# Rotary products of a local-attention layer: two full-width VectorE products in source order, halves swapped in GpSimd's sums, with new instruction orders

## The chip, the cores and the metric

The kernel runs on the 8 cores of one Trainium2 chip, one sequence of the batch to each core, with no traffic between cores. The metric is the device time in microseconds of the slowest core. All arithmetic is float32; products that need it are done in a high and a low part (`fp32r`).

## The reference, cut to what matters

Each core computes one sequence of 512 tokens with 128 features. In order: a two-stage long convolution (by Fourier products) with gates; a two-layer transformer with local attention and a gated feed-forward; a one-head attention over the whole sequence; and a layer of eight experts with two chosen per token. The change touches the two-layer transformer, in its rotary embedding. For 8 heads of 64 features:

```
def rotate_half(x):
    x1, x2 = jnp.split(x, 2, axis=-1)
    return jnp.concatenate([-x2, x1], axis=-1)
...
h = shift_token(x)
q, k, v = jnp.split(h @ wqkv, 3, axis=-1)
q = l2norm(q) * qs
k = l2norm(k) * ksc
q = q * cos * scale + rotate_half(q) * sin * scale
k = k * cos / scale + rotate_half(k) * sin / scale
o = local_attention(q, k, v)          # windows of 64, own and previous
x = x + o @ wo
```

## The kernel before, in words

The sequence is cut into four tiles of 128 tokens, taken in two pairs. Work is cut into stages, and a unit is one stage at one key. A name such as `rope.0.2.1` in this document is the stage `rope` at layer 0, tile 2, operand 1; operand 1 is k, 0 is q and 2 is v. Each engine walks through an order of units that is written out by hand in `PROGRAM`; keys of a stage always come in the same sequence, so the order text holds only the stage names. In TensorE's order the digits behind a name are the PSUM banks. Semaphores tie the engines together: a unit waits until its inputs are there and until its bank has been read by whoever had it before. There is no other scheduler: an engine that waits holds up all units behind it.

One `attention` layer goes as follows. `xT` transposes the rows of a pair, ScalarE copies them (`hT_hi`), and VectorE makes their low part (`hT_lo`). `qkv` multiplies a tile by the weights in three passes, lines 491, 492 and 494, of which the last needs the low part. ScalarE squares q and k (`sq`, line 863). VectorE sums the squares (`ssq`, line 1146) and makes the rotary products (`rope`). ScalarE makes the reciprocal norm in three small steps (`rn`, lines 873 to 878). GpSimd adds the two rotary products (`rsum`, line 1397) and multiplies by the norm (`kr`, line 1403). TensorE transposes (`qkt`, line 626), ScalarE copies. Then come `sim` (lines 633 and 648), `mx`, `ex` (line 913), `pt`, `av` (line 672), `nrm`, `ot`, `wo`, and for each pair the feed-forward with `sh`, `fl`, `fT`, `w1` and `w2`.

The rotary unit makes two arrays from the PSUM product `o`: `t2`, which holds the rotated halves times the sine table, and `t1`, which holds `o` times the cosine table. The helper `tt` at line 1014 issues all such VectorE instructions, so the profile files them under that line. The sine table in SBUF is `rope_s` for layer 0 and overlies `pack_rope` for layer 1; `t2` overlies `pack_dft`, and `t1` overlies `pack_filters` in one place of its ring.

```
tt(t2[g][:, n, :, 0:H], o[:, :, H:DH], wide(rope_s[l][:, t, n, 0:H], H), ALU.mult)
tt(t2[g][:, n, :, H:DH], o[:, :, 0:H], wide(rope_s[l][:, t, n, H:DH], H), ALU.mult).then_inc(sem["rot"], 1)
tt(t1[g4][:, n, :, :], o, wide(rope_c[l][:, t, n, :], DH), ALU.mult).then_inc(sem["rot"], 1)
```

GpSimd waits until both increments of `rot` are there and adds `t2` into `t1` in one instruction of 512 columns. There are 16 such units, 8 in each layer.

The convolution ahead of the layers goes through `hyT`, `hyV`, `hyG`, `spec`, `cvA`, `cvB`, `cvC`, `cvI` and `hyO`. `hyG` (lines 557 and 560) makes the gates of one half of the sequence; `cvA` (line 581) needs the tables of `pack_dft`; `cvB` (lines 589 to 595) needs a VectorE product of `cvA`'s result and a copy of `spec`'s (line 569).

`warm` units (line 521) are pairs of matmuls on a tile of zeros which nobody reads. There are 72 of them, and they stand in TensorE's order where it would otherwise wait. `split` units make the high and low part of a block of weights, the high part on ScalarE (line 826) and the low part on GpSimd (line 1360); `masks` is a pair of copies on ScalarE. ScalarE loads a function table (line 813) when it changes between the exponential set and the gelu set.

## Time and profile before

| what | value |
|---|---|
| runs, us | 175.39, 177.46, 189.53 |
| median, us | 177.46 |
| profiled execution, span of the slowest core, us | 172.9 |
| spans of the eight cores, us | 171.9 to 172.9 |
| granted TensorE clock, mean of a core | 0.998 to 1.000 |
| busy: TensorE, VectorE, ScalarE, GpSimd, us | 160.8, 119.5, 111.8, 69.6 |

The span goes from the first to the last instruction of a core. The time of a run also holds what lies around it: the fastest of the three runs is 175.39 - 172.9 = 2.5 us above the span of the profiled execution. TensorE's busy time holds the `warm` units, 144 matmuls.

### The profile page before, as it was taken

Reading aid. Unit: us, or ns where it says so; the run is one execution under the profiler, and the core shown is the slowest. Engines: PE = TensorE matmul, PEld = TensorE weight load, DVE = VectorE, ACT = ScalarE, POOL = GpSimd, SP = SyncE. Lnnn points to the kernel's source line nnn. Section 1 sums busy time; section 2 is a strip of 40 time slices with the busy share of each in tenths; the row PEclk is TensorE's granted clock in tenths of the full one; section 3 lists DMA queues with packets and bytes.
Section 4 is the critical chain, followed back from the end, with each engine's and each line's share of the span. In section 5 each row is a group of like instructions: output and inputs, shape, how many; then the busy total and the mean of one; then the engine's idle time right before and its main releaser. Section 6 shows DMA issues by size and latency. Waiting matters only on the chain.

```text
span 172.7 us, 4332 instructions; the slowest of 8 cores (171.9 to 172.9 us)
## 1 busy us (share of the span) xinstructions
...
## 2 busy tenths in 40 slices
...
DMA packets 3814, 11.38 MB, mean 66 GB/s; under 512 B 465, under 2 KB 1746, under 8 KB 3410
## 3 DMA queue, kind: packets, MB, share of 16 engines
...
q10 hardware_dynamic: 418, 0.33, 0.8%
q8 instruction: 12, 0.20, 0.5%
q14 instruction: 8, 0.07, 0.1%
HBM read 8.99 MB, written 0.26 MB: 54 GB/s over the span
## 4 chain that ended last, share of the span: by engine, by line
PE 59%; DVE 13%; DMA 10%; ACT 9%; issue 3%; POOL 2%; SPq 1%; DVEq 0%; ACTq 0%
DMA pack_attn<-in_attn 10%; PE ps L792 9%; PE ps L687 4%; PE ps L672 4%; PE ps L648 4%; PE ps L501 4%; PE ps L498 4%; PE ps L658 4%; PE ps L499 4%; PE ps L626 3%; PE ps L724 3%; ACT spectra L913 3%; PE ps L633 2%; PE ps L494 2%; PE ps L680 2%
## 5 line engine op out<-in xcount | busy, mean ns | idle before, releaser
L521 PE MATMUL ps<-still 128*128 128x256 f32 x144 | 24.7, 316 | 1.5 <-DVE qT L1007 1.5
L521 PEld LDWEIGHTS ps<-still 128*128 128x128 f32 x144 | 20.7, 212 | 1.6 <-DVE qT L1007 1.5
L1365 POOL TENSOR_TENSOR rs<-rs,neg_half 128x2 f32<-128x2 f32 x8 | 5.5, 694 | 35.2 <-DVE rs L1014 35.1
L991 ACT ACTIVATE pack_experts<-ps,pack_experts 128x256 f32<-128x256 f32 x32 | 12.6, 475 | 8.9 <-PE ps L501 6.7
L913 ACT ACTIVATE spectra<-ps,peak 128x128 f32<-128x128 f32 x64 | 18.2, 399 | 0.2
L792 PE MATMUL ps<-pack_experts 128*128 128x128 f32 x128 | 16.1, 276 | 0.0
L792 PEld LDWEIGHTS ps<-pack_experts 128*128 128x128 f32 x128 | 15.2, 192 | 0.7 <-issue 0.5
L1403 POOL TENSOR_TENSOR t<-t,ss 128x512 f32<-128x512 f32 x12 | 12.4, 1040 | 5.9 <-ACT ss L878 5.7
L1360 POOL TENSOR_TENSOR wqkv_lo<-pack_attn,wqkv_hi 128x512 fp32r<-128x512 f32 x6 | 7.6, 1275 | 15.1 <-ACT wqkv_hi L826 15.1
L1180 DVE TENSOR_REDUCE peak<-ps 128x4 f32<-128x512 f32 x16 | 10.6, 683 | 4.0 <-PE ps L648 4.0
L1146 DVE TENSOR_REDUCE ss<-sq 128x8 f32<-128x512 f32 x16 | 10.7, 677 | 0.7 <-ACT sq L863 0.6
L491 PE MATMUL ps<-wqkv_hi,hT_hi 128*128 128x512 f32 x24 | 10.5, 437 | 0.6 <-ACT hT_hi L850 0.6
L1332 DVE SCALAR_TENSOR_TENSOR x<-ps,lg,x 128x128 f32<-128x128 f32 x32 | 9.7, 345 | 1.9 <-PE ps L792 1.2
L813 ACT ACT_TABLE_LOAD x7 | 9.0, 1283 | 2.5 <-issue 2.4
L863 ACT ACTIVATE sq<-ps 128x512 f32<-128x512 f32 x16 | 9.5, 598 | 1.7 <-PE ps L494 1.5
L494 PE MATMUL ps<-wqkv_hi,hT_lo 128*128 128x512 f32 x24 | 9.8, 409 | 0.4 <-DVE hT_lo L1014 0.3
L1397 POOL TENSOR_TENSOR t<-t 128x512 f32<-128x512 f32 x8 | 10.2, 1280 | 0.0
L658 PE MATMUL ps<-pack_permute,spectra 128*128 128x128 f32 x64 | 9.7, 277 | 0.3 <-ACT spectra L913 0.2
L498 PE MATMUL ps<-zT_hi,e_w_hi 128*128 128x256 f32 x32 | 9.7, 304 | 0.0
L648 PEld LDWEIGHTS ps<-arena,qT 64*64 64x64 f32 x256 | 6.9, 133 | 3.2 <-ACT qT L901 2.5
L492 PE MATMUL ps<-wqkv_lo,hT_hi 128*128 128x512 f32 x24 | 9.5, 395 | 0.0
L923 ACT COPY pT<-ps 128x512 f32<-128x512 f32 x16 | 9.0, 635 | 0.6 <-PE ps L658 0.6
...
## 6 DMA issues: line engine op xcount, KB each, us to landing
...
```

The lines of the kernel that those rows point to most:

```text
L491: mm(o, acts[0], weights[0], start=True, stop=False)
L494: return mm(o, acts[1], weights[0], start=False, stop=True)
L498: mm(o, weights[0], acts[0], start=True, stop=False)
L521: last = mm(o[:, 0:CP], still[:, 0:P], still[:, 0:CP], start=True, stop=True)
L648: last = mm(o[par][q, j * FRAME:j * FRAME + n_keys], qT[ring(stage, key)][d, j, q], keys, start=False, stop=j == HEADS // 2 - 1)
L658: last = tr(o[:, j * P:(j + 1) * P], src[:, par, j, :], ident)
L792: last = mm(o[:, n * D:(n + 1) * D], eh[ring("exA", key, 4)][:, c, n * P:(n + 1) * P], w["e_w2"][:, e, c, :], start=c == 0, stop=c == EH / ...
L913: last = activation(pr[g][:, par, j, :], o[:, j * FRAME:(j + 1) * FRAME], ACT.Exp, bias=peak[:, g, par, j:j + 1])
L991: activation(eh[ring("exA", key, 4)][:, c, :], bank(stage, key, "h")[:, c * CP:(c + 1) * CP], ACT.Relu, bias=w["e_b1"][:, e, c:c + 1]).the ...
L1146: v.reduce_sum(ss[:, g4, 0, of_heads], sq[:, of_heads, :], AX).then_inc(sem["ss"], 1)
L1180: v.tensor_reduce(peak[:, g, par, :], bank("sim", (l, t), par).rearrange("p (j k) -> p j k", k=FRAME), AX, ALU.max, negate=True).then_inc( ...
L1403: g_.tensor_tensor(t1[g4][:, n, :, :], t1[g4][:, n, :, :], ss[:, g4, 2, of_heads].unsqueeze(2).to_broadcast([P, HEADS, DH]), ALU.mult).the ...
```

## The change

The sine table is stored with its halves exchanged in sign, so that each element of `o` is multiplied by the factor that it will need in the other half. VectorE then makes one product of 512 columns in the order of the source instead of two of 256 columns with the halves swapped. The swap is moved to GpSimd, which adds in two instructions of 256 columns, each over 8 runs of 32 columns. The rolled copy of the scales (`qk_rolled`, 64 KB per layer of input) is gone, since both tables now use the same scales. The number of `split`, `warm` and all other units is the same, but the orders of all four engines and the banks are new.

```diff
-    rope_sin = np.stack([two(-sin * scale * qk, sin * scale * qk), two(-sin / scale, sin / scale)], 2)
+    rope_sin = np.stack([two(sin * scale * qk, -sin * scale * qk), two(sin / scale, -sin / scale)], 2)
...
-            f"qk_rolled{l}": everywhere(np.stack([rolled(v) for v in qk])),
...
-                    tt(t2[g][:, n, :, 0:H], o[:, :, H:DH], wide(rope_s[l][:, t, n, 0:H], H), ALU.mult)
-                    tt(t2[g][:, n, :, H:DH], o[:, :, 0:H], wide(rope_s[l][:, t, n, H:DH], H), ALU.mult).then_inc(sem["rot"], 1)
-                    tt(t1[g4][:, n, :, :], o, wide(rope_c[l][:, t, n, :], DH), ALU.mult).then_inc(sem["rot"], 1)
+                    tt(t2[g][:, n, :, :], o, wide(rope_s[l][:, t, n, :]), ALU.mult).then_inc(sem["rot"], 1)
+                    tt(t1[g4][:, n, :, :], o, wide(rope_c[l][:, t, n, :]), ALU.mult).then_inc(sem["rot"], 1)
...
-                for dst, src, sc in ((rope_c, w["rope_cos"], w[f"qk_scale{l}"]), (rope_s, w["rope_sin"], w[f"qk_rolled{l}"])):
+                sc = w[f"qk_scale{l}"]
+                for dst, src in ((rope_c, w["rope_cos"]), (rope_s, w["rope_sin"])):
...
-                    g_.tensor_tensor(t1[g4][:, n, :, :], t1[g4][:, n, :, :], t2[g][:, n, :, :], ALU.add).then_inc(sem["roped"], 1)
+                    for to, of in ((slice(0, DH // 2), slice(DH // 2, DH)), (slice(DH // 2, DH), slice(0, DH // 2))):
+                        last = g_.tensor_tensor(t1[g4][:, n, :, to], t1[g4][:, n, :, to], t2[g][:, n, :, of], ALU.add)
+                    last.then_inc(sem["roped"], 1)
```

The four orders are long. These are their stretches that differ and that the text below speaks of, with the keys written out; `W` and a number stands for so many `warm` units in a row.

```
TensorE, convolution
 before: W11 hyT W4 hyV spec.0 cvA.0 hyG.0 cvB.0 hyG.1 W2 spec.1 W1 cvA.1 W1 cvB.1 W9 hyO W12 xT.0.0 W1 qkv.0.0.1
 after:  W12 hyT hyG.0 hyV spec.0 cvA.0 W2 cvB.0 hyG.1 W1 spec.1 W1 cvA.1 W2 cvB.1 W8 hyO W9 xT.0.0 W5 qkv.0.0.1
ScalarE, convolution
 before: split.wqkv0.0 masks split.wqkv0.1 split.wqkv0.2 spec.1 split.w10.0 split.w10.1 cvB.1
 after:  split.wqkv0.0 split.wqkv0.1 spec.1 cvB.1 split.wqkv0.2 split.w10.0 split.w10.1 ... xT.0.0 masks split.wqkv1.2 split.w11.0 sq.0.0.1
VectorE, layer 0
 before: ssq.0.0.1 rope.0.0.1 xT.0.1 ssq.0.0.0 rope.0.0.0 ... rope.0.2.1 mx.0.0.0 mx.0.0.1 rope.0.2.0 ssq.0.2.0
 after:  ssq.0.0.1 rope.0.0.1 ssq.0.0.0 rope.0.0.0 xT.0.1 ... rope.0.2.1 mx.0.0.0 ssq.0.2.0 rope.0.2.0 mx.0.0.1
ScalarE, layer 0
 before: ex.0.0.0 ex.0.0.1 qkt.0.1.1 qkt.0.1.0 pt.0.0.0 pt.0.0.1 rn.0.2.0 sq.0.3.0 ex.0.1.0 qkt.0.2.1 qkt.0.2.0 ex.0.1.1
 after:  ex.0.0.0 qkt.0.1.1 sq.0.3.0 qkt.0.1.0 ex.0.0.1 pt.0.0.0 rn.0.2.0 pt.0.0.1 ex.0.1.0 qkt.0.2.1 rn.0.3.1 qkt.0.2.0 ex.0.1.1
GpSimd, layer 0
 before: ... rsum.0.1.1 rsum.0.1.0 kr.0.1.1 kr.0.1.0 rsum.0.2.1 rsum.0.2.0 kr.0.2.1 kr.0.2.0 split.wqkv1.1 rsum.0.3.1 rsum.0.3.0 kr.0.3.1 kr.0.3.0
 after:  ... rsum.0.1.1 kr.0.1.1 rsum.0.1.0 kr.0.1.0 rsum.0.2.1 rsum.0.2.0 kr.0.2.1 kr.0.2.0 rsum.0.3.1 kr.0.3.1 rsum.0.3.0 kr.0.3.0 split.wqkv1.0
TensorE, from layer 0 to 1
 before: wo.0.2 wo.0.3 sh.0.1 w2.0.0 W1 xT.1.0 W4 fT.0.1 qkv.1.0.1 qkv.1.0.0 w1.0.1.0 w1.0.1.1 w1.0.1.2 qkv.1.0.2 qkv.1.1.1 w2.0.1
 after:  wo.0.2 wo.0.3 w2.0.0 sh.0.1 xT.1.0 W3 qkv.1.0.1 qkv.1.0.0 fT.0.1 qkv.1.0.2 qkv.1.1.1 w1.0.1.0 w1.0.1.1 w1.0.1.2 qkv.1.1.0 W1 w2.0.1
GpSimd, layer 1
 before: rsum.1.0.1 kr.1.0.1 rsum.1.0.0 rsum.1.1.1 kr.1.0.0 ...
 after:  rsum.1.0.1 split.l1_w.0 split.e_w1.0 rsum.1.0.0 kr.1.0.1 kr.1.0.0 ... rsum.1.3.1 split.e_w1.1 rsum.1.3.0 kr.1.3.1 split.e_w1.2 kr.1.3.0
ScalarE, layer 1
 before: xT.1.1 vc.1.0 vc.1.1 ... qkt.1.3.1 split.e_w1.3 qkt.1.3.0 ex.1.2.1 ...
 after:  vc.1.0 sq.1.0.0 sq.1.1.1 w1.0.1.0 w1.0.1.1 w1.0.1.2 rn.1.0.1 rn.1.0.0 ... w1.1.0.2 split.e_w1.3
TensorE, end of layer 1
 before: av.1.3 W1 w2.1.0 ot.1.3 wo.1.2 wo.1.3 W3 zT.0.0
 after:  av.1.3 w2.1.0 ot.1.3 W1 wo.1.2 W1 wo.1.3 W1 zT.0.0
TensorE, end: five warm units now stand behind the last exB.
```

## Rows read from the trace of the kernel before

**Rows 1.** Cores: span and granted clock.

```profile
core 0: 172.9 us, clock 1.000
```

**Rows 2.** Windows, core 0: busy time (and instructions) of each engine, clock, DMA.

```profile
46.00:61.00 15.00, 14.74 (x206) 12.18 (x202) 12.52 (x29) 14.61 (x47) 14.13 (x14) 1.00 0.09 20
90.00:111.00 21.00, 20.85 (x278) 17.07 (x280) 16.26 (x43) 20.49 (x63) 13.43 (x13) 1.00 0.20 45
```

**Rows 3.** Timeline of VectorE, a rotary unit: start, duration, instruction.

```profile
41.80 0.74 DVE L1014 TENSOR_TENSOR t<-ps,rope_s 128x256 f32<-128x256 f32 x2
42.46 0.68 DVE L1014 TENSOR_TENSOR t<-ps,rope_c 128x512 f32<-128x512 f32 x1
43.06 0.68 DVE L1146 TENSOR_REDUCE ss<-sq 128x8 f32<-128x512 f32 x1
```

**Rows 4.** Groups by form, VectorE: x count, busy, mean ns, idle before.

```profile
L1014 DVE TENSOR_TENSOR t<-ps,rope_c 128x512 f32<-128x512 f32 x6 | 4.1, 680 | 0.0
...
L1014 DVE TENSOR_TENSOR t<-ps,rope_s 128x256 f32<-128x256 f32 x8 | 3.0, 414 | 0.0
```

**Rows 5.** Timeline of GpSimd: sums, norm products, splits.

```profile
41.37 1.28 POOL L1397 TENSOR_TENSOR pack_filters<-pack_filters,pack_dft 128x512 f32<-128x512 f32 x1 [0.38 <-DVE pack_filters L1014]
42.79 1.04 POOL L1403 TENSOR_TENSOR pack_filters<-pack_filters,ss 128x512 f32<-128x512 f32 x1
43.80 2.56 POOL L1397 TENSOR_TENSOR t<-t 128x512 f32<-128x512 f32 x2
46.31 2.05 POOL L1403 TENSOR_TENSOR t<-t,ss 128x512 f32<-128x512 f32 x2
...
58.47 1.05 POOL L1403 TENSOR_TENSOR t<-t,ss 128x512 f32<-128x512 f32 x1 [0.27 <-ACT ss L878]
...
62.21 1.02 POOL L1360 TENSOR_TENSOR l_w_lo<-pack_l,l_w_hi 128x392 fp32r<-128x392 f32 x1
63.19 1.27 POOL L1360 TENSOR_TENSOR e_w_lo<-pack_experts,e_w_hi 128x512 fp32r<-128x512 f32 x1
...
71.59 0.64 POOL L1372 TENSOR_TENSOR y<-y,pack_ffn 128x256 f32<-128x256 f32 x1
72.18 2.50 POOL L1349 TENSOR_TENSOR pack_rope<-pack_rope,pack_attn 128x512 f32<-128x512 f32 x2
```

**Rows 6.** Timeline of TensorE in the convolution.

```profile
10.81 2.05 PE L569 MATMUL ps<-pack_filters 128*128 128x128 f32 x16 [0.62 <-DMA pack_filters<-in_filters]
12.96 1.16 PE L581 MATMUL ps<-arena,pack_dft 128*128 128x128 f32 x8
14.05 1.13 PE L557 MATMUL ps<-qT 1*128 1x256 f32 x4
...
16.07 1.05 PE L589 MATMUL ps<-arena,pack_dft 128*128 128x128 f32 x8
...
20.01 0.82 PE L521 MATMUL ps<-still 128*128 128x256 f32 x4
```

**Rows 7.** Timeline of VectorE in the convolution.

```profile
14.16 1.35 DVE L1014 TENSOR_TENSOR arena<-ps,spectra 128x512 f32<-128x512 f32 x3 [3.50 <-PE ps L581]
18.31 0.30 DVE L1014 TENSOR_TENSOR ps<-ps,arena 128x128 f32<-128x128 f32 x1 [2.80 <-PE ps L595]
```

**Rows 8.** The chain that ended last, between the layers: start, duration, what.

```profile
78.02 0.45 PE ps L610 x2
...
84.06 1.28 ACT L813
...
89.79 1.05 POOL pack_filters L1403
```

**Rows 9.** Timeline of TensorE: `qkt.0.3.0`, and the warm unit after `av.1.3`.

```profile
60.31 0.60 PE L626 MATMUL ps<-pack_permute,t 128*128 128x128 f32 x4
...
119.71 0.51 PE L521 MATMUL ps<-still 128*128 128x256 f32 x2
```

**Rows 10.** Timeline of ScalarE: `split.e_w1.3`.

```profile
108.89 0.65 ACT L826 CAST e_w_hi<-pack_experts 128x512 fp32r<-128x512 f32 x1
```

More of the change, by code:

```diff
@@ L157 @@
     "tensor": """
-        warm.0 warm.1 warm.2 warm.3 warm.4 warm.5 warm.6 warm.7 warm.0 warm.1 warm.2 hyT.34 warm.5 warm.6 warm.7 warm.0
-        hyV.12 spec.3 cvA.5 hyG.6 cvB.01 hyG.2 warm.3 warm.5 spec.0 warm.7 cvA.3 warm.5 cvB.40 warm.5 warm.3 warm.1
-        warm.4 warm.5 warm.3 warm.1 warm.4 warm.5 hyO.3 warm.0 warm.7 warm.1 warm.4 warm.5 warm.2 warm.6 warm.0 warm.7
-        warm.1 warm.4 warm.5 xT.2 warm.6 qkv.3 qkv.0 xT.7 qkv.1 qkv.4 qkv.5 qkv.6 qkv.2 qkv.3 qkv.1 qkt.7 warm.6 qkv.0
-        qkt.6 sim.74 qkv.5 qkv.6 qkt.1 qkt.2 pt.7 pt.3 sim.14 av.27 qkt.0 qkt.3 warm.2 pt.1 sim.20 pt.3 warm.5 warm.4
@@ new lines @@
+        spec.2 cvA.6 warm.0 warm.5 cvB.50 hyG.4 warm.5 spec.2 warm.6 cvA.1 warm.6 warm.2 cvB.05 warm.0 warm.7
+        warm.2 warm.0 warm.2 warm.2 warm.1 warm.0 hyO.4 warm.5 warm.2 warm.2 warm.2 warm.7 warm.3 warm.2 warm.6
+        warm.3 xT.5 warm.7 warm.1 warm.7 warm.2 warm.3 qkv.4 qkv.5 xT.0 warm.6 qkv.2 qkv.1 qkv.7 warm.3 qkv.3
+        qkv.5 qkv.2 qkt.4 qkv.3 qkt.1 warm.0 qkv.6 sim.40 warm.1 warm.3 qkt.5 qkv.1 qkt.3 pt.4 sim.72 pt.5 qkv.3
+        qkt.6 av.04 qkt.5 pt.6 sim.70 pt.1 ot.6 qkt.2 av.51 qkt.4 wo.6 ot.2 sim.53 wo.4 pt.7 sh.0 warm.6 pt.6
@@ new lines @@
+        pt.4 warm.3 pt.5 av.37 fT.5 av.62 ot.3 w1.0 w1.1 ot.2 w1.7 wo.4 wo.5 w2.1 sh.6 xT.5 warm.2 warm.0 warm.0
+        qkv.4 qkv.3 fT.2 qkv.0 qkv.7 w1.5 w1.4 w1.6 qkv.2 warm.3 w2.0 warm.5 xT.6 qkv.5 warm.3 qkt.1 qkt.4 qkv.7
+        qkv.0 sim.61 qkt.2 qkv.3 qkt.7 qkv.4 sim.25 qkt.6 qkv.0 pt.7 qkt.3 pt.4 sim.16 av.74 pt.3 pt.7 ot.5
+        qkv.2 av.45 wo.3 ot.2 qkt.4 pt.1 wo.5 qkt.7 pt.6 sh.3 sim.24 warm.7 av.06 warm.1 fT.3 warm.5 pt.4 pt.5
+        w1.6 w1.0 w1.1 ot.2 av.73 w2.1 ot.7 warm.3 wo.1 warm.2 wo.6 warm.0 zT.2 sh.0 l1p.51 sc.35 warm.2 warm.2
```

48 lines of the change are left out of this document (21 added, 27 removed).

## The prediction

> **What bounds the kernel now.** I read the spans and clocks of the cores first: all cores have full clock and nearly one span, so one core tells the story [rows 1]. The chain of waits comes next. Most of it is TensorE, one unit behind the other; it leaves TensorE for the DMA of `pack_dft` at the start, for VectorE in the convolution, and for ScalarE's table load and GpSimd's norm products between the layers [rows 8]. Then the busy time by stretch: in layer 0 from 46 to 61 us three engines are full at once, TensorE with 14.74 of 15 us, ScalarE with 14.61 and GpSimd with 14.13; in layer 1 from 90 to 111 us TensorE has 20.85 of 21 and ScalarE 20.49, while VectorE has 16.26 and GpSimd 13.43 [rows 2]. So VectorE, whose instructions the change takes away, is the bound in neither, and GpSimd, to which it gives an instruction, is close to it in one.
>
> **VectorE's products.** The durations alone mislead. Each 256-column product shows 0.414 us and a 512-column one 0.680 [rows 4], which would be 2 x 0.414 - 0.680 = 0.15 us per unit, 2.4 in all. But successive instructions overlap. From start to start the two short ones take 42.46 - 41.80 = 0.66 us and the long one 43.06 - 42.46 = 0.60 [rows 3]. The new unit takes 2 x 0.60 = 1.20 where the old took 1.26: 0.06 us each, 1.0 us over 16 units. I take 0.5 us per layer on VectorE, and none of it on the path where VectorE has slack. The Trainium skill, "GPSIMD Engine Reference", section 3.1, puts the dispatch of a VectorE instruction at about 156 ns; by it an instruction less would be worth 16 x 0.156 = 2.5 us. The starts in this trace show less than half of that.
>
> **GpSimd's sums.** The 512-column sum takes (46.31 - 43.80) / 2 = 1.255 us from start to start. No row shows a sum over 32-column runs. From below: a 256-column sum takes 72.18 - 71.59 = 0.59, so two take 1.18, or 0.07 less than now. From above: the 392-column split takes 1.02 and the 512-column one 1.27, which is 2.1 ns a column and 0.20 us fixed; in two halves the second would take 1.47, or 0.20 more [rows 5]. I take +0.05, near the direct row of 256 columns. Over 8 units that is 0.4 us of GpSimd per layer (-0.6 to +1.6). Norm products in [rows 5] also walk 8 heads and are not slower for it (2.05 for two), which speaks for short runs being cheap. What hides it in layer 0: the last norm product now begins at 58.47 [rows 5] and TensorE takes it at 60.31 [rows 9]. The new order puts `split.wqkv1.1` (1.27, as the split of its size) behind the sums, but puts four more sums right ahead of their own norm product. Such a pair has a gap: 42.79 - 41.37 = 1.42 instead of 1.255, so 4 x 0.17 = 0.7 us. With 0.4 for the halves the two nearly pay each other, 1.1 against 1.27, and the slack of 60.31 - (58.47 + 1.05) = 0.8 us stays. If the slack is gone, each further 0.1 us in a unit costs 0.8 us per layer.
>
> **Convolution: the one clear gain.** `hyG.0` now runs between `cvA.0` and `cvB.0`, from 14.05 to 16.07. What `cvB.0` needs, the first VectorE product, starts at 14.16 and is ready 0.69 later, at 14.85 [rows 6, 7]. So `cvB.0` starts 16.07 - 14.85 = 1.2 us later than it could. The change puts `hyG.0` ahead of `hyV`, where TensorE had four warm units and then a wait for DMA (0.62 at 10.81), and `cvA.0` cannot start before `pack_dft` is there at 12.9. The move fits barely: `hyV` goes some 1.2 us later, and `spec.0`, which now ends with 10.81 + 2.05 = 12.86, near 13.0, and `cvA.0` loses about 0.1. Two warm units (0.48) after `cvA.0` end before 14.85 plus that 0.1. From there `cvB.0`, the VectorE block that starts at 18.31, and `hyG.1` all move by 1.1 to 1.2 us, and of the two warm units at 20.01 one is gone, 0.24 us. Sum: -1.4 us (-1.0 to -1.6). On ScalarE `spec.1` and `cvB.1` now stand ahead of the later splits, which wait without harm: `xT.0.0` and `qkv.0.0.2` are over 5 us away. `masks`, two splits and five warm units behind `xT.0.0` stand where both engines wait for the copies and the low part of `xT.0.0`; as they fill these waits nearly, I count +0.2 us for them (0 to 0.3). The 64 KB less per layer of input lie behind the DMA on which the chain rests: nothing.
>
> **Layer 0.** VectorE's `xT.0.1` goes behind `rope.0.0.0`, so the low part for tiles 2 and 3 is ready about 1.8 us later and TensorE waits with `qkv.0.2.1`; in exchange GpSimd starts `rsum.0.0.0` 0.4 us earlier. `mx.0.0.1` goes behind `rope.0.2.0`, 1.9 us later. On ScalarE `rn.0.2.0` now stands ahead of `pt.0.0.1` and `rn.0.3.1` ahead of `qkt.0.2.0`, each about 1 us in which `av.0.0` and `sim.0.2` wait. The gaps fill with work that moved forward, since TensorE has 0.26 us of idle time there to give [rows 2]. I walked the units from one to the next with the old durations and come out 0.4 us later at `sim.0.3`. Then `w2.0.0` ahead of `sh.0.1` pays back: the chain has `xT.1.0`, which waits for it, at 78.02 [rows 8], and it starts about 0.6 earlier than now. Net -0.2, from -1.0 to +1.5.
>
> **Between the layers.** `w1.0.1` now stands behind `qkv.1.0.2` and `qkv.1.1.1`. The table load at 84.06 [rows 8] follows the last gelu, so it goes 1 us later. Two squares or copies that stood behind it now stand ahead of it, about 1 us of ScalarE. `kr.1.0.0`, for which the chain waits at 89.79, comes right behind `kr.1.0.1` and not after two sums: 1.4 us earlier, less the 1 us. From 90 us on TensorE and ScalarE are both full [rows 2], and by their work neither is ahead of before: 0, from -1.5 to +1.
>
> **Layer 1 and end.** `split.e_w1.3` leaves the full stretch of ScalarE [rows 10]: 0.65 long, less the overlap with the next, -0.5. The warm unit between `av.1.3` and `w2.1.0` is gone [rows 9]: -0.24, of which I keep 0.2. From `zT.0.0` the units of the chain are the same, TensorE is full with experts, and five warm units behind the last `exB` end before the output has landed: 0. VectorE's 0.06 us do nothing here.
>
> **The sum** is -1.4 - 0.2 + 0 + 0.2 (front waits of `xT.0.0`) - 0.5 - 0.2 = -2.1, from which I take off 0.3 for waits that a walk misses: -1.8. The span goes from 172.9 to 171.1. The fastest run stands 2.5 us above that span and the next 4.6; in the middle, 3.5 us, the time is 174.6. Against the median of the runs shown, 177.46, that is -1.6%, against the middle of the two near runs, 176.4, it is -1.0%. About 2% is what a measurement of this kernel can tell from no change.
>
> **Rivals.** (A) The gains of the middle stay. The 1.4 us at `kr.1.0.0` and the 0.6 at `xT.1.0` reach the end, because new waits of the order fall on warm units. That is -1.8 - 1.4 - 0.6 = -3.8, time 172.6. For it: idle and warm time in TensorE's order shrink, and it has 67 warm units ahead of its last expert instead of 72 (5 x 0.24 = 1.2 us). Against it: the two full engines of [rows 2]. (B) The short runs are dear on GpSimd, and it becomes the bound of both layers. The price is that of its sums; it decides from 0.1 us per unit, when the slack of layer 0 is used up. To end above +2%, 3.5 us, it has to bring 5.3 us, 0.33 per unit beyond that point, so a pair of half sums near 1.7 us instead of 1.255; time 179.9. The rows give 1.18 to 1.47. The Trainium skill, "GPSIMD Engine Reference", section 7, says that many small read commands cost about 102 cycles each without overlap; if the 8 runs of a half sum were such commands, this rival would come about. The norm products, 8 runs in 1.02 us, speak against it. (C) The order gives back what it wins: the late `hT_lo`, `mx.0.0.1` and the two norms ahead of copies cost 2 us in layer 0 instead of 0.4, so about 0 in all, time 176.4. (D) The halves change nothing and only the orders act, which is close to my forecast: VectorE and GpSimd in fact enter its sum with nothing.
>
> **Chances.** Forecast with D 0.53, A 0.27, B 0.08, C 0.12. A is faster by over 2%, B slower, the others within 2%; of C's cases a few end slower, so slower is 0.10. The range reaches from beyond A, with the fast level around the span (172.9 + 2.5 - 3.5 = 171.9), to C at the upper level with its bounds, 177.5 + 1.3 = 178.8; B beyond that stays out.
>
> **What would show it.** `cvB.0` at 15.0 instead of 16.07, and `xT.0.0` 1.4 us earlier than before. Rotary units of 1.20 us from start to start. Half sums of 0.6 to 0.7 us each. `sim.0.3` about 1 us earlier than before, `xT.1.0` near 76, `kr.1.0.0` near 87.5 to 88.5. The forecast is wrong if half sums are above 0.75, if TensorE shows waits over 2 us in all between 40 and 60 us, or if the chain leaves TensorE for GpSimd in layer 0.

## The result, and the profile after

The changed kernel is **slower, by 2.2%**: ratio 1.0216 to the kernel before, 95% interval 1.0168 to 1.0264. That it is slower is clear; whether by more than 2% is not, since the interval holds 2%. Its runs are 178.9, 178.92 and 179.2 us (one more, 191.22, was disturbed, and so were some runs of nearly every kernel below; for these the spans of the undisturbed cores stand in place of a time). The forecast was 174.6 us, with 171.9 to 178.8 around it and 0.10 for slower by over 2%. The profiled execution is the run of 178.9 us. First its cores, as in [rows 1]:

```profile
core 0: 176.0 us, clock 0.990
core 1: 173.6 us, clock 1.000
...
core 3: 173.3 us, clock 1.000
...
core 7: 177.0 us, clock 0.981
```

Two losses lie on top of each other. Cores at full clock end at 173.3 to 174.3 us, where before all eight were at 171.9 to 172.9: about 1 us. Cores 0 and 7 have a lower mean clock and end 2 to 4 us behind the others, and the metric is the slowest core. Every one of the three runs near 179 us has at least one core with a lower mean clock, and that core is the slowest. The windows of core 7 (busy time and instructions of each engine, clock, DMA share, GB/s) show when:

```profile
5.00:10.00 5.00, 4.32 (x23) 3.54 (x22) 3.14 (x13) 0.75 (x2) 1.17 (x2) 0.98 0.91 273
10.00:14.00 4.00, 4.00 (x16) 3.12 (x15) 0.30 (x1) 0.37 (x1) 0.00 (x0) 0.50 1.03 337
14.00:16.50 2.50, 2.50 (x14) 2.50 (x14) 0.13 (x1) 0.00 (x0) 0.00 (x0) 0.50 0.98 332
17.00:22.00 5.00, 4.69 (x35) 3.97 (x34) 2.40 (x8) 2.00 (x5) 0.58 (x1) 1.00 0.98 317
```

From 10 to past 16.5 us TensorE had 0.50, the lower of its two levels. The timeline of TensorE on that core, as in [rows 6], shows what came ahead of it and what it cost:

```profile
8.24 1.12 PE L556 MATMUL ps<-qT 1*128 1x256 f32 x4 [0.68 <-DMA pack_mix<-in_mix]
9.30 1.64 PE L559 MATMUL ps<-pack_mix,arena 128*128 128x256 f32 x4
...
13.46 3.45 PE L568 MATMUL ps<-pack_filters 128*128 128x128 f32 x16
16.75 1.06 PE L580 MATMUL ps<-arena,pack_dft 128*128 128x128 f32 x8
```

And core 3, which kept its clock:

```profile
8.54 1.13 PE L559 MATMUL ps<-pack_mix,arena 128*128 128x256 f32 x4
...
11.01 1.95 PE L568 MATMUL ps<-pack_filters 128*128 128x128 f32 x16
12.80 1.06 PE L580 MATMUL ps<-arena,pack_dft 128*128 128x128 f32 x8
13.61 0.72 PE L520 MATMUL ps<-still 128*128 128x256 f32 x4
14.64 1.16 PE L588 MATMUL ps<-arena,pack_dft 128*128 128x128 f32 x8 [0.31 <-DVE arena L1013]
```

`hyG.0` (lines 556 and 559) now stands right behind `hyT`. On core 7 its input `pack_mix` lands late, TensorE waits 0.68 us with nothing in front of it, and soon after the clock falls. `spec.0` (line 568) takes 3.45 us instead of 1.95, and `cvA.0` (line 580) starts at 16.75 instead of 12.80. Core 7 keeps this distance: its `xT.0.0` is 3.9 us behind that of core 3, and its span 3.7. Core 0 waited 1.63 us for `pack_mix`, lost its clock too and has `xT.0.0` 2.9 us behind core 3; the other six cores waited 0.33 us or less in front of `hyG.0` and kept theirs.

**The new instructions.** VectorE and GpSimd of core 1, as in [rows 3] and [rows 5]:

```profile
42.73 0.68 DVE L1013 TENSOR_TENSOR t<-ps,rope_s 128x512 f32<-128x512 f32 x1
43.32 0.68 DVE L1013 TENSOR_TENSOR t<-ps,rope_c 128x512 f32<-128x512 f32 x1
43.92 0.68 DVE L1145 TENSOR_REDUCE ss<-sq 128x8 f32<-128x512 f32 x1
```

```profile
47.99 2.81 POOL L1396 TENSOR_TENSOR t<-t,pack_dft 128x256 f32<-128x256 f32 x4
50.74 2.09 POOL L1403 TENSOR_TENSOR t<-t,ss 128x512 f32<-128x512 f32 x2
...
91.00 1.41 POOL L1396 TENSOR_TENSOR t<-t 128x256 f32<-128x256 f32 x2
92.55 1.04 POOL L1403 TENSOR_TENSOR t<-t,ss 128x512 f32<-128x512 f32 x1
93.56 1.43 POOL L1396 TENSOR_TENSOR t<-t,pack_dft 128x256 f32<-128x256 f32 x2
```

VectorE's unit is 43.92 - 42.73 = 1.19 us, as forecast. Four half sums take 50.74 - 47.99 = 2.75, so a pair 1.38, which with the other rows is 1.38 to 1.40 instead of 1.255. In layer 1 an operand (pair and norm product) costs 93.56 - 91.00 = 2.56.

**The chain in layer 1.** In the kernel before it was on GpSimd from 86.30 to 90.84, ending with the norm product at 89.79 of [rows 8] (core 0: start, duration, what):

```profile
86.30 1.05 POOL pack_filters L1403
87.35 1.24 POOL pack_filters L1397
```

Now it is there almost without a break from 80.72 to 98.75. The last nine us of it (core 1; `issue` is time in which the engine waits for nothing that the profile shows):

```profile
90.00 1.04 POOL t L1403
91.04 1.38 POOL t L1396 x2
...
92.55 1.04 POOL t L1403
93.60 1.40 POOL t L1396 x2
...
95.13 1.04 POOL t L1403
96.17 1.39 POOL t L1396 x2
...
97.69 1.05 POOL t L1403
98.75 0.04 issue
98.79 0.67 PE ps L625 x4
```

The window answers to [rows 2], here for core 1: GpSimd, the last of the busy times, has 15.91 us where it had 13.43 on core 0 (13.24 on core 1), and TensorE 19.98 where it had 20.85. Two of GpSimd's instructions there are splits that the new order moved in.

```profile
90.00:111.00 21.00, 19.98 (x259) 16.27 (x257) 14.43 (x31) 20.13 (x61) 15.91 (x19) 1.00 0.15 33
```

**The account on cores at full clock.** I read the starts of the same units on TensorE in both traces. Core 3, us:

| stretch | before | after | change | forecast |
|---|---|---|---|---|
| start to `xT.0.0` | 32.48 | 31.74 | -0.74 | -1.4 |
| `xT.0.0` to `sim.0.3` | 28.06 | 28.57 | +0.51 | +0.6 |
| `sim.0.3` to `xT.1.0` | 16.92 | 15.40 | -1.52 | -0.6 |
| `xT.1.0` to `sim.1.2` | 22.28 | 23.60 | +1.32 | 0 |
| `sim.1.2` to `zT.0.0` | 24.16 | 25.25 | +1.09 | -0.7 |
| `zT.0.0` to the end | 48.40 | 48.74 | +0.34 | 0 |
| span | 172.3 | 173.3 | +1.0 | -2.1 |

One unit of 0.7 us, `qkv.1.3.2`, moved from the fourth stretch into the fifth, so the fair changes of these two are about +2.0 and +0.4. What follows works with the whole way from `xT.0.0` to `zT.0.0`, here 91.42 against 92.82 us, which I call **the way**. The cores at full clock differ in it by little (before 91.41 to 91.48, after 92.70 to 92.82, in the kernels below by up to 0.18), so it tells kernels apart that their times cannot. Each value comes from one profiled execution.

### The profile page after: what moved, and what is told of

Its sections match the earlier page's. It is cut to its first block, busy times and chain, and to the rows that moved or that the text cites. A ratio compares the mean times of both kernels' runs of the same rounds, so it can differ in the third digit from the quotient of the medians.

```text
span 177.0 us, 4332 instructions; the slowest of 8 cores (173.3 to 177.0 us)
## 1 busy us (share of the span) xinstructions
PE 166.9 (94%) x1532; PEld 143.9 (81%) x1532; DVE 119.6 (68%) x392; ACT 111.2 (63%) x291; POOL 72.0 (41%) x92
## 4 chain that ended last, share of the span: by engine, by line
PE 54%; ACT 15%; POOL 12%; issue 7%; DVE 6%; DMA 4%; ACTq 0%; POOLq 0%
PE ps L791 8%; PE ps L520 5%; ACT spectra L912 5%; DMA pack_mix<-in_mix 4%; PE ps L497 3%; PE ps L686 3%; POOL t L1396 3%; PE ps L500 3%; PE ps L568 3%; PE ps L498 3%; PE ps L671 3%; POOL pack_filters L1396 2%; POOL t L1403 2%; POOL pack_filters L1403 2%; PE ps L657 2%
## 5 line engine op out<-in xcount | busy, mean ns | idle before, releaser
L520 PE MATMUL ps<-still 128*128 128x256 f32 x144 | 28.1, 323 | 2.7 <-DVE qT L1006 1.5
L520 PEld LDWEIGHTS ps<-still 128*128 128x128 f32 x144 | 22.0, 211 | 5.2 <-issue 3.2
L791 PE MATMUL ps<-pack_experts 128*128 128x128 f32 x128 | 15.5, 275 | 0.0
L1396 POOL TENSOR_TENSOR t<-t 128x256 f32<-128x256 f32 x16 | 11.3, 729 | 1.1 <-DVE t L1013 1.1
L671 PEld LDWEIGHTS ps<-vskew,pT 128*64 128x64 f32 x128 | 8.1, 137 | 1.7 <-ACT pT L922 0.9
```

The lines of the kernel that those rows point to most:

```text
L520: last = mm(o[:, 0:CP], still[:, 0:P], still[:, 0:CP], start=True, stop=True)
L671: last = mm(o[q, j * (DH + 1):(j + 1) * (DH + 1)], weights[:, par, j, q], values[:, t, 2 * j + par, :], start=True, stop=True)
L791: last = mm(o[:, n * D:(n + 1) * D], eh[ring("exA", key, 4)][:, c, n * P:(n + 1) * P], w["e_w2"][:, e, c, :], start=c == 0, stop=c == EH / ...
L1396: last = g_.tensor_tensor(t1[g4][:, n, :, to], t1[g4][:, n, :, to], t2[g][:, n, :, of], ALU.add)
```

## The experiments

**1. The rotary change alone**, with the orders and banks of before.

```diff
 rotary code, tables and half sums: as changed
-PROGRAM: as changed
+PROGRAM: as before
```

> The rotary change alone (512-column products, half sums on GpSimd) with all orders and banks of the kernel before. Theory 1, the orders carry most of the loss and the half sums a small part: a pair of half sums takes 1.40 us from start to start instead of 1.255, some of it hidden, so all cores 0.3 to 1.2 us longer than before, no core with a lowered TensorE clock, ratio 1.002 to 1.007. Theory 2, the half sums are the cause of the loss: ratio 1.012 or more, with GpSimd on the chain in layer 0.

Undisturbed cores: spans 171.9 to 172.7 and one of 174.3, clock 1.000; the way 91.80 and 91.86 us. It is 0.15 us shorter than before up to `xT.1.1` and 0.56 longer from there. So the rotary change costs 0.4 us in the old orders, and in layer 1 alone.

**2. The orders alone**, with the old rotary code.

```diff
-rotary code, tables and half sums: as changed
+rotary code, tables and one 512-column sum: as before
 PROGRAM: as changed
```

> The new orders and banks of all engines with the rotary products and the single 512-column sum of the kernel before. Theory 1: some cores show half the TensorE clock for a stretch between 10 and 20 us and are 2.5 to 3.5 us longer than the others; the cores at full clock are at 172.2 to 173.0 us, about 1 us shorter than with the half sums; ratio 1.01 to 1.02. Theory 2: ratio 1.00 or below. Not different in both: the slowest core is set by the clock.

177.25, 179.77, 180.72 and 182.16 us; the best run has one core of eight at clock 0.99. In the profiled execution (182.16) five cores were at 0.97 to 0.99, with spans up to 180.4. On its two cores at clock 1.000 the way is 92.19 and 92.17. So the orders bring the lost clock and 0.76 us of the way, and the half sums the other 0.6.

**3. The changed kernel with four warm units behind `hyT`**, taken from the end of the order.

```diff
-hyT hyG.0 hyV spec.0 cvA.0 ... last exB W5
+hyT W4 hyG.0 hyV spec.0 cvA.0 ... last exB W1
```

> The changed kernel, with four of the five warm units that stand behind the last expert moved back to behind hyT, ahead of hyG.0. Theory 1, TensorE is too idle around hyT and hyG.0 on some cores and is granted half the clock there: all cores at full clock, slowest core 174.0 to 175.0 us, ratio 0.995 to 1.01, cvA.0 some 0.9 us later. Theory 3, it is not the missing warm units but the one-row matmuls of hyG.0 or the wait for pack_mix: lowered clocks in as many cores as in the changed kernel, ratio 1.02.

176.41 to 177.21 us, spans 173.5 to 174.5, all cores at full clock. TensorE on core 7:

```profile
7.63 1.19 PE L520 MATMUL ps<-still 128*128 128x256 f32 x8
8.76 1.13 PE L556 MATMUL ps<-qT 1*128 1x256 f32 x4
...
12.28 1.95 PE L568 MATMUL ps<-pack_filters 128*128 128x128 f32 x16
14.07 1.06 PE L580 MATMUL ps<-arena,pack_dft 128*128 128x128 f32 x8
```

The warm units fill the time up to 8.76, the wait for `pack_mix` is gone, and `spec.0` takes 1.95 us. They also push `cvA.0` to 14.07, 1.3 us later than on core 3 of the changed kernel. That is the trade: about 0.8 us of span on every core (median 174.35 against 173.5 for the cores at full clock) for 3.7 on the unlucky ones. With its clock whole the kernel still takes 1.5 to 2.3 us more than the 174.95 us of the kernel before in the same series, so the lost clock is about half of the loss in time.

**4. Only `hyG.0` ahead of `hyV` in the kernel before**, two of the four warm units left behind `hyT`.

```diff
-hyT W4 hyV spec.0 cvA.0 hyG.0 cvB.0
+hyT W2 hyG.0 hyV spec.0 cvA.0 W2 cvB.0
```

> The kernel before with one unit moved: hyG.0 ahead of hyV as in the changed kernel, with two warm units behind hyT and two behind cvA.0. Theory 1: hyO and xT.0.0 come 0.6 to 1.2 us earlier, and as the layers behind them are as before, all of it reaches the end: ratio 0.993 to 0.996; with two warm units left the clock stays full. Theory 3: lowered clocks on some cores, ratio 1.01.

174.59 us in the one run in which all cores kept their clock (the kernel before: 174.95), 178.27 and 178.7 in two others. Two warm units were expected to keep the clock and did not: 4 of 34 cores lost it. In the profiled execution, cores at full clock: spans 172.2 to 172.6, `xT.0.0` at 32.4 to 32.8 with `cvA.0` at 13.5 to 13.9. Two cores lost clock (0.990 and 0.981) and ended at 174.3 and 176.8. The move of `hyG.0` gives nothing: `cvB.0` follows `cvA.0` after 1.84 us instead of 3.11, and `cvA.0` itself comes about 1 us later than its tables would let it.

**5. Only the warm units taken away in the kernel before.**

```diff
-hyT W4 hyV spec.0 cvA.0 hyG.0 cvB.0 ... last exB
+hyT hyV spec.0 cvA.0 hyG.0 cvB.0 ... last exB W4
```

> The kernel before with one edit: the four warm units between hyT and hyV stand at the end of TensorE's order instead. hyG.0 stays behind cvA.0. Theory 1 (the row of warm units behind hyT keeps the clock): some cores show half clock from about 10 us for 3.4 or 6.8 us, as they do with the changed kernel, and these cores end 2 to 4 us behind the others, at 175 to 176; time 178 to 180. Theory 3 (the early one-row matmuls of hyG.0, or its wait for a late DMA, cost the clock): all cores at full clock, spans 172 to 173 as before, time within 1 us of the kernel before. The conclusion of theory 1 needs only the clock column of the cores.

176.63 us, spans 171.7 to 174.8; three cores at 0.990, with `cvA.0` at 13.2 to 13.5 instead of 11.7 to 12.3. Core 6, TensorE:

```profile
8.85 2.08 PE L547 MATMUL ps<-pack_mix,arena 128*128 128x128 f32 x8 [0.89 <-DVE arena L1015]
10.71 2.66 PE L570 MATMUL ps<-pack_filters 128*128 128x128 f32 x16
```

So taking the warm units away loses the clock, without the move of `hyG.0`. The price is smaller than the 2 to 4 us a core and the 178 to 180 us that were expected: `xT.0.0` is late by 1.5 us here and by 2.9 and 3.9 us in the changed kernel. There `hyG.0`, which here comes at 14.20, behind `cvA.0` and at full clock, stands ahead of `hyV`, and on core 7 of the changed kernel the stretch at 0.50 is longer as well, from 10 to past 16.5 us, where here the clock is back at 0.90 in the window from 12 to 13 us. Counted over all runs, of the cores with a mean clock above 0.95 those under 0.995: 5 of 142 with the kernel before, 12 of 28 in this experiment, 20 of 62 in the changed kernel and experiment 2, and 3 of 144 in the six kernels with the new orders and warm units behind `hyT`.

**6. ScalarE's order at the end of layer 1**, on top of experiment 3.

```diff
-ScalarE: ot.1.1 ex.1.2.1 pt.1.2.0 qkt.1.3.1 qkt.1.3.0 pt.1.2.1
+ScalarE: ot.1.1 qkt.1.3.1 qkt.1.3.0 ex.1.2.1 pt.1.2.0 pt.1.2.1
-TensorE: qkt.1.3.0 pt.1.2.1 sh.1.0 sim.1.3
+TensorE: qkt.1.3.0 sh.1.0 sim.1.3 pt.1.2.1
```

> The run with the changed kernel and its four last warm units behind hyT, and one more edit at the end of layer 1: in ScalarE's order the copies qkt.1.3.1 and qkt.1.3.0 stand ahead of ex.1.2.1 and pt.1.2.0, and in TensorE's order pt.1.2.1 stands behind sim.1.3. Theory 1a (ScalarE's order at the end of layer 1 carries the 2.4 us that the changed kernel loses between xT.1.0 and zT.0.0): sim.1.3 comes 2 us earlier, the stretch from xT.1.0 to zT.0.0 falls from 48.8 us to about 47, the spans from 174.0 to about 172.2. Theory 2 (the half sums on GpSimd carry it, through the late norm products): the stretch stays within 0.3 of 48.8. Middle (GpSimd's order with the splits between the sums carries it): also near 48.8, and then the next kernel tells it apart.

176.37 to 176.66 us in three runs, 178.52 in one with a core at 0.99, spans 174.1 to 174.6, the way 92.81 and 92.76 against 92.73. `sim.1.3` comes 0.2 to 0.3 us sooner and `zT.0.0` does not. This theory of mine fell.

**7. Orders put together, old rotary:** TensorE's convolution of before, the new orders in layer 0 up to `xT.1.0`, those of before behind it.

```diff
 up to xT.0.0: TensorE as before
-up to xT.1.0: as before
+up to xT.1.0: all engines as changed
 behind xT.1.0: as before
```

> The rotary code of before with orders put together: TensorE's convolution of before up to xT.0.0, the new orders of all engines up to xT.1.0, and the orders of before from there on. Theory 1 (the gain of the new orders lies in layer 0 alone, 1.05 us between xT.0.0 and xT.1.0; convolution and layer 1 are better in the old ones): all cores at full clock, xT.0.0 at 32.8, xT.1.0 near 76.8 against 77.85, zT.0.0 near 123.2, spans 171.0 to 171.8, ratio to before 0.994. Rival (the 1.05 us are spent again in waits behind xT.1.0, since layer 1 has been tuned to the end of the old layer 0): xT.1.0 at 76.8, zT.0.0 at 124.2, spans 172 to 173, ratio 1.000.

177.69 us in its best run. Undisturbed cores at full clock end at 172.4 to 173.3; the way is 92.24 and 92.20, so 0.8 longer than before. `xT.1.0` came 1.1 us sooner and `xT.1.1` 0.8 later. Half of the cores (21 of the 42 with a mean clock above 0.95) also lost clock, on core 2 in another place: it has 0.85 in the window from 80 to 90 us.

**8. The same orders with the new rotary.**

> The same orders as the hybrid kernel, with the changed rotary code (two 512-column products on VectorE, two half sums on GpSimd). The difference to the hybrid with the old rotary is the price of the rotary change alone, in orders without the new layer 1. Theory 1 (half sums are hidden): 0 to +0.3 us of span. Theory 2 (half sums count on the path, 0.15 us for each of 8 sums in a layer or both): +1.2 to +2.4 us. If it is below nothing, VectorE's shorter units reach the path.

176.6 us; the way 92.81 and 92.80. The half sums cost 0.58 us in these orders.

**9. The old handover in the new orders**, on top of experiment 3.

```diff
-TensorE: wo.0.3 w2.0.0 sh.0.1 xT.1.0 W3 qkv.1.0.1 qkv.1.0.0 fT.0.1
+TensorE: wo.0.3 sh.0.1 w2.0.0 xT.1.0 W3 fT.0.1 qkv.1.0.1 qkv.1.0.0
-VectorE: w2.0.0 sh.0.1 xT.1.0 fl.0.1 rope.1.0.1 fT.0.1
+VectorE: sh.0.1 w2.0.0 fl.0.1 xT.1.0 fT.0.1 rope.1.0.1
```

> The changed kernel with its four last warm units behind hyT, and with the old handover between the layers: sh.0.1 ahead of w2.0.0 in the orders of TensorE and VectorE, fl.0.1 ahead of xT.1.0 on VectorE, and fT.0.1 ahead of qkv.1.0.1 on TensorE, ahead of sq.1.0.1 on ScalarE and ahead of rope.1.0.1 on VectorE. Theory H (the new handover trades the feed-forward of pair 1 for an early xT.1.0, and this is where 0.5 us are lost): from xT.0.0 to xT.1.1 it takes 54.2 us instead of 54.75 in the same kernel without the edit, and the spans go from 174.2 to 173.7; xT.1.0 itself comes about 0.6 us later. Rival R (the loss is complete by sim.0.3, 28.5 us behind xT.0.0 instead of 28.1, and the handover adds nothing): xT.1.1 at 54.7 and spans at 174.2 as without the edit.

177.36 and 177.48 us, spans 174.8 to 175.6, the way 93.45 and 93.46. My theory fell at the other sign. `fT.0.1` came 0.6 us sooner and `xT.1.0` 1.35 later; `xT.1.1` came 0.7 later, and this distance stays up to `zT.0.0`. So the new handover was worth 0.7 us in the new orders.

**10. The new orders from `xT.1.1` on**, those of before ahead of it, old rotary. With 7 it leaves out the handover, from `xT.1.0` to `xT.1.1`, which is old in both.

```diff
-behind xT.1.1: as before
+behind xT.1.1: all engines as changed
```

> The old rotary code; the orders of before up to xT.1.1 (GpSimd: up to kr.1.0.0), the new orders from there on. It is the complement of the hybrid kernel, which had the new orders in layer 0. Theory 1b (all of the 0.8 us that the new orders cost on a core at full clock is made in layer 0 and at the handover; in layer 1 they are worth nothing either way): from xT.0.0 to zT.0.0 91.4 us, as before, within 0.3, and spans of 172 to 172.6. Rival (layer 1 in the new orders loses by itself, and the hybrid lost for another reason): 92.2 or more, spans near 173. If it is shorter than 91.1, the new orders of layer 1 are a gain that was hidden: the forecast had 0.7 for the split and the warm unit there.

178.12 us, the way 93.83 and 93.75, 2.4 longer than before; six of eight cores also lost clock, one of them in a window from 90 to 95 us. The 0.8 of experiment 7 and the 2.4 of this one do not add up to the 0.76 of both orders together. But the 2.4 us need not be the price of the new layer 1 alone, since there is a wait at the seam. TensorE's new order has `qkt.1.0.0` right behind `qkt.1.0.1`, GpSimd's is still the old one up to `kr.1.0.0`, with two sums ahead of it, and TensorE waits there 2.28 us for that norm product on cores 0 and 3, against 0.2 in the kernel before. How much of the 2.4 us this wait carries was not tried.

**11. The new rotary in layer 0 alone**, orders of before.

```diff
+if l:  two 256-column products on VectorE, one 512-column sum on GpSimd
+else:  one product of 512 columns for each table, two half sums
```

> The orders of before; the new rotary code in layer 0, and in layer 1 the old way on the new table: two 256-column products on VectorE and one 512-column sum on GpSimd. With the new rotary in both layers and the old orders, the stretch from xT.0.0 to xT.1.1 was 0.15 us shorter than before and the rest of the way to zT.0.0 0.56 longer. Theory (the half sums cost where GpSimd's norm products are waited for, which is in layer 1 alone): from xT.0.0 to zT.0.0 91.3 us (before 91.42, new rotary in both layers 91.83), so it is the fastest of all by 0.15 us. Rival (the 0.15 us are worked off in waits of layer 1): 91.4 to 91.5, as before.

Six undisturbed cores: spans 171.4 to 172.4, all but one at 171.8 or less; the way 91.26 and 91.33, 0.1 us shorter than before. It has the shortest way of all versions, by less than a timing could tell.

**12. Contiguous halves**, rotary change in the old orders. GpSimd's two instructions add heads 0 to 3 and 4 to 7; the exchange of a head's halves is left out.

```diff
-for to, of in ((slice(0, DH // 2), slice(DH // 2, DH)), (slice(DH // 2, DH), slice(0, DH // 2))):
+for of in (slice(0, HEADS // 2), slice(HEADS // 2, HEADS)):
```

> The new rotary code in the old orders, but GpSimd's two instructions take heads 0 to 3 and heads 4 to 7, each 256 contiguous columns; the exchange of the halves of a head is left out. It splits the price of a pair of sums (1.40 us from start to start instead of 1.255). If the runs of 32 columns are dear: a pair takes 1.18 to 1.25 us, as the 256-column sum with contiguous columns took 0.59. If a second instruction is what costs: 1.35 to 1.45 as with the runs of 32 columns.

GpSimd, core 1, contiguous halves:

```profile
86.09 1.44 POOL L1395 TENSOR_TENSOR pack_filters<-pack_filters,pack_dft 128x256 f32<-128x256 f32 x2
87.48 1.43 POOL L1395 TENSOR_TENSOR t<-t 128x256 f32<-128x256 f32 x2
88.87 1.04 POOL L1402 TENSOR_TENSOR pack_filters<-pack_filters,ss 128x512 f32<-128x512 f32 x1
```

And runs of 32 columns, experiment 1:

```profile
86.51 1.43 POOL L1395 TENSOR_TENSOR pack_filters<-pack_filters,pack_dft 128x256 f32<-128x256 f32 x2
87.90 1.43 POOL L1395 TENSOR_TENSOR t<-t 128x256 f32<-128x256 f32 x2
89.28 1.05 POOL L1402 TENSOR_TENSOR pack_filters<-pack_filters,ss 128x512 f32<-128x512 f32 x1
```

Start to start both are 1.39 us. The short runs are free; it is the second instruction that costs 0.14.

**13. Sums in pairs on GpSimd**, tiles 1 and 2 of layer 1, on top of experiment 3.

```diff
-rsum.1.1.1 kr.1.1.1 rsum.1.1.0 kr.1.1.0 rsum.1.2.1 kr.1.2.1 rsum.1.2.0 kr.1.2.0
+rsum.1.1.1 rsum.1.1.0 kr.1.1.1 kr.1.1.0 rsum.1.2.1 rsum.1.2.0 kr.1.2.1 kr.1.2.0
```

> The changed kernel with its four last warm units behind hyT, and in GpSimd's order, for tiles 1 and 2 of layer 1, the two sums ahead of the two norm products (rsum rsum kr kr), as before, instead of each norm product right behind its own sum. The chain of the changed kernel runs through GpSimd from 88 to 98.7 us, in units of 2.57 us of which 0.15 is the gap between a sum and its own product. Theory G (GpSimd is the bound of this stretch and the gaps count): four gaps less, xT.0.0 to sim.1.2 66.9 to 67.1 us instead of 67.52, and the spans 0.3 to 0.6 us shorter than 174.2. Rival (the first product of a tile comes one sum later, 1.4 us, and this eats the gain): 67.5 or more, spans 174.2 or more.

176.79 us, and 181.38 in a second run in which one core had 0.981 and ended at 179.5. Profiled spans 174.4 to 174.9, the way 93.45 and 93.35, 0.7 longer. TensorE of core 1, two of its waits for GpSimd's products:

```profile
93.52 0.66 PE L625 MATMUL ps<-pack_permute,t 128*128 128x128 f32 x4 [0.95 <-POOL t L1403]
...
98.30 0.65 PE L625 MATMUL ps<-pack_permute,t 128*128 128x128 f32 x4 [0.78 <-POOL t L1403]
```

In experiment 3 the same two waits are 0.30 and 0.56 us. The gap of 0.15 us between a sum and its own product is real, but in pairs the product of the k operand comes one sum later, and TensorE waits for that one.

**14. The two edits of layer 1 for which the prediction counted 0.7 us**, on the kernel of experiment 11.

```diff
-ScalarE: qkt.1.3.1 split.e_w1.3 qkt.1.3.0 ... w1.1.0.2 ot.1.2
+ScalarE: qkt.1.3.1 qkt.1.3.0 ... w1.1.0.2 split.e_w1.3 ot.1.2
-TensorE: av.1.3 W1 w2.1.0
+TensorE: av.1.3 w2.1.0 ... last exB W1
```

> The kernel with the orders of before and the new rotary in layer 0 alone, and the two edits of the end of layer 1 for which the prediction counted 0.7 us: on ScalarE split.e_w1.3 behind the copy of w1.1.0.2, on TensorE the warm unit between av.1.3 and w2.1.0 at the end of the order. By the prediction: from sim.1.2 to zT.0.0 23.45 us instead of 24.15, spans of 170.7 to 171.7. Rival (the split lies in slack of ScalarE, which then waits for TensorE, and the warm unit fills a wait): 24.15 within 0.1, spans of 171.4 to 172.4, ratio to before 0.998 to 1.000. Between them, with the warm unit alone on the path: 23.9.

Undisturbed cores 172.1 to 172.4 us; from `sim.1.2` to `zT.0.0` 24.75 to 24.78 instead of 24.15 and 24.17. It loses 0.6 where 0.7 were to be won. On core 3, VectorE (first fence) and GpSimd (second):

```profile
118.87 0.42 DVE L1013 TENSOR_TENSOR t<-ps,rden 128x256 f32<-128x256 f32 x1
119.22 1.12 DVE L1013 TENSOR_TENSOR x<-x,y 128x256 f32<-128x256 f32 x1
```

```profile
118.78 1.27 POOL L1362 TENSOR_TENSOR e_w_lo<-pack_experts,e_w_hi 128x512 fp32r<-128x512 f32 x1 [5.26 <-ACT e_w_hi L825]
```

`add2.0`, the sum of `x` and `y`, takes 1.12 us. GpSimd's part of the split follows ScalarE's, so it moved too, and lies over `add2.0` until 120.05.

**15. The same with `add2.0` earlier**, where the changed kernel has it.

```diff
-VectorE: w1.1.0.0 w1.1.0.1 w1.1.0.2 nrm.1.3.0 add2.0 nrm.1.3.1
+VectorE: w1.1.0.0 add2.0 w1.1.0.1 w1.1.0.2 nrm.1.3.0 nrm.1.3.1
```

> The kernel before this one with the split and the warm unit moved was 0.6 us slower than without these edits: VectorE's add2.0, 256 columns from two SBUF operands, took 1.12 us instead of 0.42 while GpSimd ran split.e_w1.3 beside it. Here add2.0 stands behind w1.1.0.0 in VectorE's order, as in the changed kernel, so that the two do not meet. If the meeting was all of the 0.6 us: from sim.1.2 to zT.0.0 24.1 to 24.2 us, as without the edits, and the prediction's 0.7 us are then worth nothing at all. If the edits are a gain behind the meeting, as the prediction had it: 23.5 us, spans of 170.7 to 171.7. If ScalarE's later copies cost as well: 24.4 or more.

VectorE on core 6, with the split at 118.83:

```profile
117.48 0.41 DVE L1013 TENSOR_TENSOR x<-x,y 128x256 f32<-128x256 f32 x1
```

The stretch is 24.14 and 24.15 us and the spans 171.8 and 172.0, as without the edits. The collision was all of the loss, and in the orders of before the edits are worth nothing.

**16. The orders alone with warm units behind `hyT`.**

> The old rotary code with the new orders, four warm units behind hyT instead of at the end, so that the clock stays full. Against the kernel before: the new orders alone without the lost clock; against the changed kernel with its warm units behind hyT: the half sums alone. Expected from the stretches of the earlier runs: xT.0.0 to zT.0.0 92.2 us, spans of 173.3 to 173.9, ratio to before 1.010; the half sums then 0.6 us. If the half sums carried more, spans would be at 172.5 and the ratio at 1.003.

175.68 to 175.85 us in three runs with spans 172.9 to 174.0, and 179.47 in a fourth, the profiled one. There seven cores are at 173.3 to 174.1, with a way of 92.13 to 92.25, and core 0 lost its clock (0.981) and ended at 177.7, although the four warm units ran behind `hyT`. Its TensorE:

```profile
9.58 1.13 PE L558 MATMUL ps<-qT 1*128 1x256 f32 x4 [1.28 <-DMA pack_mix<-in_mix]
...
14.52 3.62 PE L570 MATMUL ps<-pack_filters 128*128 128x128 f32 x16
```

`pack_mix` came later than four warm units last. In the traces kept of orders with `hyG.0` ahead of `hyV` eight cores waited 0.68 us or more for a DMA in front of `hyG.0`, in experiments 2, 4 and this one and in the changed kernel, and all eight lost the clock; of those that waited less, two did (0.33 and 0.34 us, experiment 2). So the warm units work as far as they cover this wait. On GpSimd, core 1, the full-width sums in the same order:

```profile
91.55 1.27 POOL L1398 TENSOR_TENSOR t<-t 128x512 f32<-128x512 f32 x1
92.97 1.04 POOL L1404 TENSOR_TENSOR t<-t,ss 128x512 f32<-128x512 f32 x1
93.97 1.29 POOL L1398 TENSOR_TENSOR t<-t,pack_dft 128x512 f32<-128x512 f32 x1
```

An operand takes 2.42 us here and 2.56 with half sums. Against experiment 17 on the same chip it is 1.0 us less time and 0.7 of the way, of which 0.1 is that experiment's own edit.

**17. The split back in its old place**, on top of experiment 3.

```diff
-ScalarE: qkt.1.3.1 qkt.1.3.0 ... w1.1.0.2 split.e_w1.3
+ScalarE: qkt.1.3.1 split.e_w1.3 qkt.1.3.0 ... w1.1.0.2
```

> The changed kernel with its four last warm units behind hyT, and split.e_w1.3 back between qkt.1.3.1 and qkt.1.3.0 in ScalarE's order. By the prediction (ScalarE is full there, the move was worth 0.5 us): from sim.1.2 to zT.0.0 25.7 us instead of 25.22, spans near 174.7. Rival (ScalarE waits for TensorE there anyway): 25.2 within 0.15, spans near 174.2.

176.65 and 176.87 us; from `sim.1.2` to `zT.0.0` 25.36 and 25.33 instead of 25.22. In the new orders the move of the split is worth 0.1 us.

## Why the prediction was wrong, step by step

- **"Convolution: the one clear gain" failed, and it is the dearest miss.** It booked -1.4 us. It asked whether the warm units behind `hyT` were in the way, and not what they kept up. They kept TensorE at full clock while `pack_mix` was on its way, and experiments 3 and 5 show this from both sides: put back, the clock is kept on all 32 cores of experiment 3 and lost on 3 of the 144 of six kernels; taken out of the old kernel, it is lost there on 12 of 28. On core 7 that is 3.7 us against core 3. It does not explain the sign alone: with the clock whole the kernel is still slower than before, where -1.8 us was forecast. The term also rested on one core: `pack_dft` let `cvA.0` start at 12.96 on core 0 [rows 6], but at 12.01 on core 1 of the same execution and at 11.6 to 12.4 on most cores of experiment 1. In the new order `cvA.0` cannot start before 12.8, since TensorE's own row of units ends there. `cvB.0` at 15.0 came as forecast (14.6 to 15.3), but the old order reaches `xT.0.0` at 31.6 to 32.4 in experiment 1, no later than the new one with 31.7 to 32.4. The "move fits barely" was the warning: experiment 4 puts the worth of the move at nothing.
- **"Between the layers", 0 from -1.5 to +1, failed.** From `xT.1.0` to `sim.1.2` a core at full clock lost about 2.0 us when the moved unit is counted, the largest miss on these cores. The 0.9 us that `xT.1.0` came earlier than forecast pay back less than half of it. The forecast took the two full engines for the bound there; the chain ran over GpSimd, which was not full [rows 2].
- **"Layer 1 and end", -0.7, failed.** From `sim.1.2` to `zT.0.0` it is about +0.4 with the moved unit counted. ScalarE's window is full [rows 2], and I took a split out of it at 0.5 of its 0.65 us. Experiments 15 (split and warm unit, old orders) and 17 (split, new orders) give 0.0 and 0.1 us. A busy share of 98% did not make ScalarE the bound at that instruction.
- **GpSimd's sums were mis-sized.** I took +0.05 us per unit, near the 256-column row (0.59); measured are +0.13 to +0.14. The bound worked out from the two splits, 1.47 for a pair, was the nearer one (1.39). The half sums cost 0.4 us of the way in the old orders and 0.55 to 0.6 in the new ones. By the prediction they decide from 0.1 us per unit in layer 0. In fact layer 0 hides them (experiments 1 and 11 are even 0.1 shorter there, by VectorE's part as I take it) and layer 1 does not: its chain ran through a GpSimd product already before [rows 8]. The sum had GpSimd's part at nothing there.
- **Layer 0 was walked rightly up to `sim.0.3`** (+0.6 forecast with the front waits, +0.51 measured, +0.37 to +0.40 for the orders alone). The gain at `xT.1.0` came too, even larger, and near 76 as forecast (76.02 on core 1); `kr.1.0.0` began at 87.4 instead of 89.61. But the step then took `xT.1.0` for the end, and `xT.1.1` came 1.0 us later than before. Why is open: that `fl.0.1` and `fT.0.1` stand behind what was pulled forward is the near guess, but with both put back (experiment 9) `xT.1.1` came 0.7 us later still.
- **From span to time.** The sum added 3.5 us, the middle of 2.5 and 4.6. All runs below 183 us whose spans are known stand 1.8 to 2.4 us above their slowest core, those of the changed kernel 1.8 to 1.9. With 1.9 the forecast would have been 173.0: its span of 171.1 was 5.9 us below the measured 177.0, and that the time missed by 4.3 only was luck. The spans of the run of 177.46, from which the 4.6 came, are not known.
- **The signs it named** hardly spoke: a half sum starts 0.70 us behind the other (0.75 was the limit), TensorE's waits from 40 to 60 us are 0.8 us in all on core 1, and the chain is on GpSimd in layer 0 from 39.28 to 42.91 only. None of them looked at the clock or at layer 1.
- **Rivals.** B named the right engine for 0.6 of the 1.4 us that the way lost, but for both layers, where layer 1 alone pays, and with a mechanism that is not at work: the Trainium skill, "GPSIMD Engine Reference", section 7, lets many small reads cost extra, and experiment 12 finds 1.39 us with and without them. C had the orders give back what they win, but in layer 0, which cost 0.5 us up to `sim.0.3` and not 2. None of the four had the lost clock in it.
- **VectorE** was right: 1.19 us a unit where 1.20 was forecast, 0.07 us less than before. By the Trainium skill, "GPSIMD Engine Reference", section 3.1, I had weighed 0.156 us for an instruction less; the starts give less than half of it. An instruction more on GpSimd did cost 0.14 us.

**How far it is settled.** That the missing warm units cost the clock: shown. That the wait in front of `hyG.0` brings the loss is read from eight cores and was not tried by itself, and why two cores lost it after 0.33 us and others did not is open. Half sums, 0.4 to 0.6 us: shown by four pairs of kernels (before and 1, 2 and the changed kernel, 7 and 8, 16 and 3). The other 0.76 us of the way belong to the orders, and where in them is open: experiments 6, 9, 10 and 13 each undid a part and made it no better. The +0.34 us behind `zT.0.0` I did not follow. The 0.7 us of the warm unit and the split are shown to be nothing in the old orders; in the new ones the split is worth 0.1 and the warm unit was not tried.
